# Split projections: products of the activation's high part first, those of its low part last

## The edit

In all three functions the loops are split in two. First come the products of the activation's high part, with the high and the low weights (eight of twelve), behind a wait for the high part alone; then a wait for the low part, and the products of the low part with the high weights (four of twelve). Both halves of the bank are begun before either is ended, under one start at its first product and one stop at its last. The counts and shapes of the products, the orders of the projections, and the other engines' programs stay.

```diff
--- before.py
+++ after.py
@@ -434,61 +434,77 @@
                         last = nc.tensor.transpose(bank[:, at:at + P], src[:, t, k * P:(k + 1) * P], ident[:, :])
                 last.then_inc(pj_full[pj_bank(name, i)], 1)
 
-            def parts(x, w):
-                return ((x[0], w_hi[w]), (x[1], w_hi[w]), (x[0], w_lo[w]))
-
-            def feature_major(name, i):
-
-                src, w, col = FEATURE[name]
-                j = i - 1 if (name, src) == ("C.K", "M.cT") else i
+            def wait_high(src, i):
+                pe.wait_ge(hi_done[src], unit(src[0], i) + 1)
+
+            def wait_low(src, i):
                 if src == "B.cT":
                     pe.wait_ge(ctx_low, unit("B", i) + 1)
                 else:
-                    pe.wait_ge(pj_free[pj_bank(src, j)], pj_use(src, j))
+                    pe.wait_ge(pj_free[pj_bank(src, i)], pj_use(src, i))
+
+            def feature_major(name, i):
+
+                src, w, col = FEATURE[name]
+                j = i - 1 if (name, src) == ("C.K", "M.cT") else i
+                hi, lo = OP[src]
+                wait_high(src, j)
                 first_weights(name, i)
                 if unit(name[0], i) == 0:
                     pe.wait_ge(bias_done, "ABMC".index(name[0]) + 1)
                 bank = claim(name, i)
                 for m in range(2):
-                    n = 0
+                    at = slice(col + m * P, col + (m + 1) * P)
                     for k in range(KC):
-                        for x, wt in parts(OP[src], w):
-                            last = nc.tensor.matmul(bank[:, m * TOK:(m + 1) * TOK],
-                                                    wt[:, k, col + m * P:col + (m + 1) * P], x[:, k, :],
-                                                    start=(n == 0), stop=(n == 3 * KC - 1))
-                            n += 1
+                        nc.tensor.matmul(bank[:, m * TOK:(m + 1) * TOK], w_hi[w][:, k, at], hi[:, k, :],
+                                         start=(m == 0 and k == 0), stop=False)
+                        nc.tensor.matmul(bank[:, m * TOK:(m + 1) * TOK], w_lo[w][:, k, at], hi[:, k, :],
+                                         start=False, stop=False)
+                wait_low(src, j)
+                for m in range(2):
+                    at = slice(col + m * P, col + (m + 1) * P)
+                    for k in range(KC):
+                        last = nc.tensor.matmul(bank[:, m * TOK:(m + 1) * TOK], w_hi[w][:, k, at], lo[:, k, :],
+                                                start=False, stop=(m == 1 and k == KC - 1))
                 last.then_inc(pj_full[pj_bank(name, i)], 1)
 
             def token_major(name, i):
 
                 src, w, col = TOKEN[name]
-                if src == "B.cT":
-                    pe.wait_ge(ctx_low, unit("B", i) + 1)
-                else:
-                    pe.wait_ge(pj_free[pj_bank(src, i)], pj_use(src, i))
+                hi, lo = OP[src]
+                wait_high(src, i)
                 first_weights(name, i)
                 bank = claim(name, i)
                 for t in range(T):
-                    n = 0
+                    at = slice(t * P, (t + 1) * P)
                     for k in range(KC):
-                        for x, wt in parts(OP[src], w):
-                            last = nc.tensor.matmul(bank[:, t * H:(t + 1) * H], x[:, k, t * P:(t + 1) * P],
-                                                    wt[:, k, col:col + H],
-                                                    start=(n == 0), stop=(n == 3 * KC - 1))
-                            n += 1
+                        nc.tensor.matmul(bank[:, t * H:(t + 1) * H], hi[:, k, at], w_hi[w][:, k, col:col + H],
+                                         start=(t == 0 and k == 0), stop=False)
+                        nc.tensor.matmul(bank[:, t * H:(t + 1) * H], hi[:, k, at], w_lo[w][:, k, col:col + H],
+                                         start=False, stop=False)
+                wait_low(src, i)
+                for t in range(T):
+                    at = slice(t * P, (t + 1) * P)
+                    for k in range(KC):
+                        last = nc.tensor.matmul(bank[:, t * H:(t + 1) * H], lo[:, k, at], w_hi[w][:, k, col:col + H],
+                                                start=False, stop=(t == T - 1 and k == KC - 1))
                 last.then_inc(pj_full[pj_bank(name, i)], 1)
 
             def mlp_out(t, part, i):
 
                 u = unit("M", i)
                 first_weights(f"M.Y{t}{'ab'[part]}", i)
+                pe.wait_ge(h_hi_done, GELU * u + GELU // 2 * (part + 1))
+                bank = pj[pj_bank(f"M.Y{t}", i)] if part else claim(f"M.Y{t}", i)
+                at = slice(t * P, (t + 1) * P)
+                inner = range(part * FF // P // 2, (part + 1) * FF // P // 2)
+                for k in inner:
+                    nc.tensor.matmul(bank[:, 0:H], h_hi[:, k, at], w_hi["M_2"][:, k, :], start=(k == 0), stop=False)
+                    nc.tensor.matmul(bank[:, 0:H], h_hi[:, k, at], w_lo["M_2"][:, k, :], start=False, stop=False)
                 pe.wait_ge(h_lo_done, GELU * u + GELU // 2 * (part + 1))
-                bank = pj[pj_bank(f"M.Y{t}", i)] if part else claim(f"M.Y{t}", i)
-                for k in range(part * FF // P // 2, (part + 1) * FF // P // 2):
-                    for n, (x, wt) in enumerate(((h_hi, w_hi["M_2"]), (h_lo, w_hi["M_2"]), (h_hi, w_lo["M_2"]))):
-                        last = nc.tensor.matmul(bank[:, 0:H], x[:, k, t * P:(t + 1) * P],
-                                                wt[:, k, :], start=(k == 0 and n == 0),
-                                                stop=(k == FF // P - 1 and n == 2))
+                for k in inner:
+                    last = nc.tensor.matmul(bank[:, 0:H], h_lo[:, k, at], w_hi["M_2"][:, k, :],
+                                            start=False, stop=(k == FF // P - 1))
                 if part:
                     last.then_inc(pj_full[pj_bank(f"M.Y{t}", i)], 1)
```

More of the change, by code:

```diff
@@ L435, in turn @@
                 last.then_inc(pj_full[pj_bank(name, i)], 1)
-            def parts(x, w):
-                return ((x[0], w_hi[w]), (x[1], w_hi[w]), (x[0], w_lo[w]))
+            def wait_high(src, i):
+                pe.wait_ge(hi_done[src], unit(src[0], i) + 1)
+            def wait_low(src, i):
+                if src == "B.cT":
+                    pe.wait_ge(ctx_low, unit("B", i) + 1)
+                else:
+                    pe.wait_ge(pj_free[pj_bank(src, i)], pj_use(src, i))
             def feature_major(name, i):
```

## What the kernel has to compute

```python
# layer 0 (stages A, B, M of the kernel)
ln = layernorm(x, ln1_s, ln1_b)
q, k, v = split(ln @ w_qkv + b_qkv, 3)
x = x + merge(attention(q, k, v, ltor_mask)) @ w_ao + b_ao          # A
q = layernorm(x, ln2_s, ln2_b) @ w_q + b_q
k, v = split(ctx_2048 @ w_kv + b_kv, 2)
x = x + merge(attention(q, k, v, cross_mask)) @ w_co + b_co         # B
x = x + gelu(layernorm(x, ln3_s, ln3_b) @ w1 + b1) @ w2 + b2        # M, 256 -> 1024 -> 256
# layer 1 (stage C)
a = layernorm(ctx_2048, ln_gamma, ln_beta)
Q, K, V = x @ Wq.T, a @ Wk.T, a @ Wv.T
y = x + tanh(gate) * (merge(softmax(Q K^T / 4, masked) V) @ Wo.T)
```

## Where the time went without the edit

| what | value |
|---|---|
| time, median of 3 runs | 915.01 us |
| profiled execution: time, span | 918.7 us, 916.9 us |
| TensorE matmul busy | 860.6 us (94%) |
| TensorE weight loads busy | 817.8 us (89%) |
| VectorE busy | 653.2 us (71%) |
| ScalarE busy | 576.4 us (63%) |
| GpSimd busy | 556.7 us (61%) |
| mean granted TensorE clock | 0.966 |
| chain that ended last, by engine | PE 67%, DVE 19%, POOL 5%, issue 4%, ACT 3% |

### Its profile

One profiled execution on the slowest core, in us unless ns is written; L12 is line 12 of the kernel. 1 busy time (PEld: TensorE's weight loads), 2 busy tenths in 40 slices (PEclk: granted clock), 3 DMA queues, 4 the chain that ended last, 5 costly groups with the idle time before them and its releaser, 6 DMA issues.

```text
span 916.9 us, 24416 instructions
## 1 busy us (share of the span) xinstructions
PE 860.6 (94%) x9808; PEld 817.8 (89%) x9808; DVE 653.2 (71%) x1474; ACT 576.4 (63%) x1083; POOL 556.7 (61%) x565
## 2 busy tenths in 40 slices
PE   6687899999999999999999999999999999998885
PEld 5577888999999999999999999999999999998884
DVE  5746567778787787778787777778777777767543
ACT  5443555858485775858485776848485775748352
POOL 1436392948567592948567593948577592937231
PEclk9577899999999999999999999999999999999997
DMA  9000000010101010010101011010101010010000
GB/s 292 2 24 19 25 19 13 3 43 13 43 14 44 14 28 28 1 44 13 43 13 44 12 30 28 2 43 14 43 12 44 13 31 15 2 44 1 26 12 13
DMA packets 34142, 26.75 MB, mean 29 GB/s; under 512 B 12784, under 2 KB 33392, under 8 KB 34032
## 3 DMA queue, kind: packets, MB, share of 16 engines
q1 hardware_dynamic: 34032, 25.20, 9.3%
HBM read 20.99 MB, written 4.19 MB: 27 GB/s over the span
## 4 chain that ended last, share of the span: by engine, by line
PE 67%; DVE 19%; POOL 5%; issue 4%; ACT 3%; DMA 0%; DVEq 0%; SPq 0%; ACTq 0%; POOLq 0%
PE pj L456 21%; PE pj L475 13%; PE s_bank L539 11%; PE s_bank L525 8%; PE s_bank L514 6%; DVE vz_AC L1277 4%; PE pj L489 3%; PE pj L434 3%; DVE oT_AC_lo L1255 3%; DVE prob_AC L1285 3%; DVE stats L1325 2%; POOL prob_AC L1829 1%; PE pj L423 1%; DVE x L1309 1%; POOL prob_AC L1823 1%
## 5 line engine op out<-in xcount | busy, mean ns | idle before, releaser
L1809 POOL TENSOR_TENSOR rstd<-var_eps,half 128x2 f32<-128x2 f32 x64 | 46.7, 730 | 222.0 <-DVE var_eps L1336 222.0
L1829 POOL TENSOR_TENSOR prob_AC<-prob_AC,rmax_C 128x512 f32<-128x512 f32 x64 | 68.2, 1068 | 81.8 <-DVE rmax_C L1290 81.7
L943 ACT ACTIVATE prob_AC<-s_bank 128x512 f32<-128x512 f32 x128 | 73.7, 615 | 68.6 <-PE s_bank L525 68.3
L935 ACT ACTIVATE k<-pj,kbias,consts 128x256 f32<-128x256 f32 x192 | 92.6, 565 | 32.5 <-PE pj L456 30.0
L514 PE MATMUL s_bank<-k,q 64*128 64x128 f32 x1536 | 100.9, 281 | 8.5 <-ACT q L922 5.6
L514 PEld LDWEIGHTS s_bank<-k,q 64*128 64x128 f32 x1536 | 91.6, 190 | 15.4 <-ACT q L922 6.2
L1823 POOL TENSOR_TENSOR prob_B<-prob_B,maskB_off 128x512 f32<-128x512 f32 x64 | 81.5, 1285 | 14.0 <-DVE prob_B L1285 13.8
L1823 POOL TENSOR_TENSOR prob_AC<-prob_AC,maskA_off 128x512 f32<-128x512 f32 x64 | 81.0, 1275 | 13.5 <-DVE prob_AC L1285 13.5
L1836 POOL TENSOR_TENSOR h_lo<-g,h_hi 128x512 fp32r<-128x512 f32 x64 | 82.4, 1298 | 3.4 <-DVE h_hi L1794 3.4
L525 PE MATMUL s_bank<-consts,prob_AC 128*128 128x128 f32 x512 | 73.5, 282 | 11.1 <-POOL prob_AC L1829 8.1
L895 ACT ACTIVATE oT_AC_hi<-pj,bias 128x256 fp32r<-128x256 f32 x64 | 26.8, 471 | 87.8 <-PE pj L552 87.7
(11 more groups left out here) (207 smaller groups left out, 2937.1 us busy)
## 6 DMA issues: line engine op xcount, KB each, us to landing
x_in<-in_x SPq DMA_DIRECT2D x16, 256.0 KB, 2.7
ctx_b<-in_ctx_features SPq DMA_DIRECT2D x16, 256.0 KB, 3.0
ctx_c<-in_ctx SPq DMA_DIRECT2D x16, 256.0 KB, 3.1
out<-y SPq DMA_DIRECT2D x16, 256.0 KB, 2.2
maskB<-in_mask_Bx1xSxS_ff SPq DMA_DIRECT2D x32, 64.0 KB, 2.6
g<-in_w_M SPq DMA_DIRECT2D x2, 512.0 KB, 6.5
prob_AC<-in_w_A_qkv SPq DMA_DIRECT2D x3, 256.0 KB, 4.1
prob_B<-in_w_B_kv SPq DMA_DIRECT2D x2, 256.0 KB, 4.9
```

Source lines behind the costliest of these rows:

```text
L935: last = nc.scalar.activation(k2[:, m, :, s, :], k_all[:, m], ACT.Identity, bias=kbias[:, "ABC".index(a), s, m:m + 1], scale=parity[:, 2 + ...
L943: nc.scalar.activation(prob[a][:, r, :, :].rearrange("p n k -> p (n k)"), s_bank[r][:, :], ACT.Exp).then_inc(turned_in[a], 1)
L1809: nc.gpsimd.tensor_tensor(rstd[:, n, :], var_eps[:, n, :], half[:, :], ALU.pow).then_inc(ln_rstd[l], 1)
L1829: nc.gpsimd.tensor_tensor(p3, p3, rmax[a][:, r, :].unsqueeze(2).broadcast_to([P, BL * TILE, S]), ALU.subtract).then_inc(shifted[a], 1)
```

## Timing with the edit

Change in run time: -1.5%.

The kernel after takes 901.23 us, the median of four runs (900.03 to 902.61), against 915.72 us for the kernel before, run beside it (912.89 to 917.56). The ratio is 0.9845, with a 95% interval of 0.9815 to 0.9875: 14.5 us less.

The account below looks back on a forecast made before the run. The prediction took TensorE to bound the kernel: 915 us, less 9 in the steady stretch and 4 in fill and drain, gives 902 us, with 895 to 909 as the range.

Parts of the forecast that it names:

- TensorE bounds the steady stretch, and no product is added: Between 160 and 800 us TensorE is busy 634 of 640 us; no product is added, and one extra mid-projection wait costs nothing.
- The steady gain, taken as 9 us of at most 13.7: Steady stretch: removing low-part stalls saves 9 us; load waits of 10.7 and 3.0 us give the upper bound.
- the bounds of 6 and 13.7: Steady-stretch saving: at least the 6 us matmuls alone show idle, at most 13.7 us of load waits for low parts.
- The eight products cover the gaps, at most 0.8 us: Steady stretch: eight of twelve products now come first, 0.95 us of work, covering gaps of at most 0.8 us.
- What returns would be met at VectorE: Steady stretch: VectorE, busy 490 of 640 us, keeps its order, so an earlier TensorE meets some later results unready; hence 9 us.
- Fill and drain, taken as 4 us: Outside the steady stretch: exposed low parts cost 6 us, some returning as waits on GpSimd and ScalarE; 4 us saved.
- The seven load gaps at output projections: Seven of 32 load-wait places, outside the steady stretch, priced at 0.85 us each, 6 us.
- The way to end slower, a price of 0.02 us for each wait and each gap reappearing: VectorE's order holds the loop, gaps reappear at the next softmax block, waits cost 6 us: 921 us; slower 0.03.

## Afterwards

### Why the prediction was right

The main cause of the outcome is shown: TensorE no longer stands still at the head of a projection while VectorE makes the operand's low part. With the changed order of products and the wait left at the front, the kernel took 917.27 us, 1.0009 of the time before; with the wait behind eight products, 901.23 us, 0.9845. With the wait behind one product it was 911.91 us, and the steady iteration regained 0.31 us of the 0.72 that eight products regain (51.57 us with the wait in front, 50.85 behind eight).

- **TensorE bounds the steady stretch, and no product is added.** This held. TensorE was busy 634.0 of 640 us before and 635.65 after, and did 148 more matmuls in them, about 100 by the shorter iteration. The extra wait costs nothing to be seen: in the fill of the kernel after the eight high products of A's query projection start at 54.37 us, its low ones at 55.32, and the next projection at 55.79, with no gap.
- **The steady gain, taken as 9 us of at most 13.7.** This held. The iteration went from 51.52 to 50.85 us; over thirteen steady iterations that is 8.7 us, between the bounds of 6 and 13.7. With the late wait in the steady iterations alone, the kernel took 906.41 us, with the iteration at 50.85.
- **The eight products cover the gaps, at most 0.8 us.** This held. In one iteration of the kernel after, VectorE's low part of A's output ended at 391.24 us and the high products ran from 390.88 to 391.83; none of the 13.7 us of load gaps for low parts at these places is left in the steady stretch.
- **What returns would be met at VectorE.** This step failed in the engine. With the late wait at A's output projection alone the iteration took 51.05 us, 0.52 less than with all waits in front; with C's and B's closed too it took 51.00. So C's gap, 4.8 us over 640 (B's shows none), was closed for at most 0.05 us per iteration, and the gaps ahead of the softmax turns rose from 2.7 to 6.4 us. The wait there is for GpSimd, which shifts A's scores. The prediction had left GpSimd to the fill and drain.
- **Fill and drain, taken as 4 us.** It came out at about 6, with a term that was missing, the granted clock. With the late wait in the ends alone the kernel took 909.76 us, 0.9933 of before, which is 6.1 us (4.1 to 8.2). The seven load gaps at output projections there were priced at 0.85 us each, 6 us, though they are 11.2 us long; 5.3 us of them are left, nearly all for the high part, so 5.9 were closed, of which some 4 reached the time, as worked out below. The clock adds to that. The traces of before and after differ by 9.3 us ahead of the first tile, and by 20.5 us at half clock (47.8 and 27.3 us, 1.2 instead of 2.4 GHz). Two kernels with one and the same fill differed by 4.1 us, of which 1.1 stood before the clock first fell, for 10.3 us at half clock: 0.29 per us. The line through 26 runs of the kernel before, which spent 44 to 64 us of each run so, gives 0.34. The kernel before had 54.8 us on average in these runs and the one after 48.6 in its four: about 2 us of time. So 14.5 us are 8.7 in the steady iterations, about 2 by the clock, and some 4 by waits gone from fill and drain. The last is what remains, not measured by itself. Apart, the late wait in the steady iterations gave 9.5 us by its ratio (7.1 to 11.9) and in the ends 6.1, together 15.7 against 14.2 for both at once; within these intervals the parts add up.
- **The way to end slower, a price of 0.02 us for each wait and each gap reappearing.** It did not come about: the changed order with the wait in front took 1.0009 of the time before. Half of it is there in small: C's gap does reappear at a softmax block, though GpSimd holds it and not VectorE.

The Trainium skill, "TensorE: Matmul & The Clock Gate", section "Terms", puts the penalty of throttled time at about that time times one minus the granted share, 0.5 us per us at half clock. The measurements here, 0.34 and 0.29, lie below and decide; TensorE also waits in that time, as its 27.8 busy of 32 us show.

Whether the change brings up the clock earlier or met luck is only partly settled. The four kernels with the late wait at A's output in the fill and eight products ahead of it averaged 45.7 us at half clock over 18 runs, kernels that waited in front there 55.0 us over 40 runs; with one product ahead of the wait it was 54.4 us over ten. That points to the change, at about 9 us of half clock; single runs spread from 32 to 57 and from 44 to 66, so a pair of traces shows neither.

The single start per bank goes with the new order, which opens both halves before either is complete. The Trainium skill, "PSUM — Partial Sum Buffer", section "The four PSUM rules", states that two groups open at once in one bank and quadrant can't both use the first-product flag, as the second clears what marks the first one's sums. No run here tried it.

### What to carry to other kernels

When an in-order engine waits for the last of several operands, issue what needs only the early ones first, and put the late wait behind it; what is gained grows with the work ahead of the wait until the gap is covered: one product of 0.12 us in each of three gaps gave 0.31 us per iteration, eight products gave 0.72. Closed gaps do not add up: one place, the output projection that ends the iteration, gave 0.52 of 0.72 us, and two more together 0.05, as the gap moved to another engine's result. After each gap closed, look which engine the next wait is for. Compare steady stretches by the step from one output tile to the next, and treat fill by the granted clock of several runs, not of one trace.

### What was not expected of the hardware

The time at half clock differs from run to run of one kernel: mean clocks of 0.965 to 0.976 over 26 runs of the kernel before, with times of 912.4 to 919.5 us, the longest at the lowest clocks (correlation of half-clock time and time 0.88). A further run, of 4,527.53 us, is left out. Two traces with the same fill were some 3 us apart for it, nearly as much as the closed waits of fill and drain were worth. The start differs too: TensorE's first scores came between 21.1 and 22.7 us in the eight traces. The Trainium skill, "TensorE: Matmul & The Clock Gate", section "What's actually happening", says that the number of products at the low clock differs between runs of one kernel; the mean clocks agree, with 44 to 64 us at half clock in those 26 runs.

The chain that ended last changed hands for a wait of 0.3 us per iteration. Its line for the kernel after:

```profile
POOL 44%; PE 34%; DVE 11%; issue 6%; ACT 4%; DMA 0%; SPq 0%; DVEq 0%; ACTq 0%; POOLq 0%
```

Before, TensorE had 67% of it and GpSimd 5%. Yet in the steady stretch after, GpSimd is busy 436 of 640 us and TensorE 636. In the steady iteration looked at, the chain goes through GpSimd for almost 30 us and then back to TensorE's turn of A's softmax tiles:

```profile
404.83 1.05 POOL prob_AC L1845
...
434.37 0.63 PE s_bank L541 x4
```

Both readings hold, for different questions. The busy time in the windows says that TensorE is all but full: a faster GpSimd should give back little more than TensorE's wait for it, which no run tried. The chain says where work saved on TensorE no longer counts: with the late wait at A's output alone TensorE had 82% of the chain and GpSimd 6%, and with the late wait at C's and B's as well it had 37% and GpSimd 43%, for 0.05 us per iteration. C's output projection starts at 424.68 us in the iteration shown, inside GpSimd's 30 us; A's stands outside them, at 390.88 us.
